# Row numbers one chunk ahead, gathers one by one among GpSimd's products, and the store of x last in a chunk

**Trace summary.** How to read it: one execution, slowest core, us unless ns; L and a number is a source line. 1 busy time by engine, 2 the same in 40 slices (tenths; PEclk the granted TensorE clock), 3 DMA queues, 4 the chain that set the end, 5 groups by cost and what they waited for, 6 DMA issues and landing times.

```text
span 654.7 us, 7691 instructions
## 1 busy us (share of the span) xinstructions
PE 614.7 (94%) x1949; PEld 365.3 (56%) x1949; DVE 545.0 (83%) x495; ACT 300.4 (46%) x347; POOL 485.2 (74%) x331
## 2 busy tenths in 40 slices
PE   0765999999999999999999999999999999999998
PEld 0223655456565656556665656565566656565553
DVE  0444986998989898998989898989989899989881
ACT  0322453635455454536355454645364554534333
POOL 6757798989988888979898888889788864802120
PEclk9986999999999999999999999999999999999999
DMA  7689598796969789696969698785959595947500
GB/s 226 157 215 261 153 253 247 184 243 157 259 138 256 193 201 244 160 249 140 257 140 258 153 234 210 203 245 147 257 137 256 143 252 153 218 104 186 135 1 0
DMA packets 101717, 124.75 MB, mean 191 GB/s; under 512 B 41531, under 2 KB 44475, under 8 KB 101446
## 3 DMA queue, kind: packets, MB, share of 16 engines
q1 hardware_dynamic: 96582, 123.29, 72.7%
q0 software_dynamic: 5120, 1.29, 1.6%
HBM read 121.55 MB, written 2.98 MB: 190 GB/s over the span
## 4 chain that ended last, share of the span: by engine, by line
PE 76%; POOL 14%; issue 4%; DMA 2%; SPq 2%; DVE 1%; ACT 1%; POOLq 0%; ACTq 0%
PE acc L712 35%; PE acc L688 29%; PE acc L670 10%; POOL emb L412 6%; POOL hl L257 3%; POOL z L249 3%; POOL hlb L430 2%; PE zs L784 1%; DMA xrep<-xT 1%; SPq L320 1%; DMA emb<-table,rows_sb 1%; SPq L342 1%; PE zs L732 1%; DVE zs L507 1%; DVE zf L507 1%
## 5 line engine op out<-in xcount | busy, mean ns | idle before, releaser
L688 PE MATMUL acc<-hl,w_sb 128*128 128x512 f32 (+1 forms) x640 | 244.1, 498 | 1.4 <-ACT hl L832 1.4
L507 DVE TENSOR_TENSOR zf<-xrep,h 128x1024 f32<-128x1024 f32 x160 | 193.8, 1211 | 48.0 <-ACT h L802 30.7
L832 ACT CAST hl<-zs 128x1024 fp32r<-128x1024 f32 x112 | 113.6, 1014 | 185.0 <-DVE zs L507 146.1
L412 POOL DMA_INDIRECT emb<-table,rows_sb x160 | 156.1, 976 | 55.4 <-issue 41.4
L688 PEld LDWEIGHTS acc<-hl,w_sb 128*128 128x128 f32 (+1 forms) x640 | 120.7, 190 | 106.1 <-issue 78.5
L712 PE MATMUL acc<-zf,w1f_sb 128*128 128x512 f32 x320 | 154.5, 606 | 13.1 <-DVE zf L507 13.1
L430 POOL TENSOR_TENSOR hlb<-zb,hlb 128x1024 fp32r<-128x1024 f32 x48 | 114.1, 2377 | 68.2 <-ACT hlb L825 67.9
L712 PE MATMUL acc<-zf,w2f_sb 128*128 128x512 f32 x320 | 150.8, 593 | 1.1 <-DVE zf L507 1.0
L535 DVE TENSOR_TENSOR hl<-zs,hl 128x1024 fp32r<-128x1024 f32 x112 | 136.3, 1217 | 17.6 <-ACT hl L832 17.5
L507 DVE TENSOR_TENSOR zs<-xrep,h 128x1024 f32<-128x1024 f32 x112 | 136.8, 1222 | 0.0
L257 POOL TENSOR_TENSOR hl<-z,hl 117x1024 fp32r<-117x1024 f32 (+1 forms) x57 | 120.8, 2121 | 6.6 <-ACT hl L814 6.6
(11 more groups left out here) (41 smaller groups left out, 148.7 us busy)
## 6 DMA issues: line engine op xcount, KB each, us to landing
xrep<-xT SPq DMA_DIRECT2D x304, 256.0 KB, 5.3
xb<-xT SPq DMA_DIRECT2D x112, 234.0 KB
xrep<-xT SPq DMA_DIRECT2D x32, 128.0 KB
xa<-xT SPq DMA_DIRECT2D x16, 234.0 KB
emb<-table,rows_sb POOLq DMA_INDIRECT x160
xT<-emb SPq DMA_DIRECT2D x16, 72.0 KB, 2.3
pre_dram<-xrep SPq DMA_DIRECT2D x1, 1024.0 KB, 7.7
xrep<-pre_dram SPq DMA_DIRECT2D x1, 1024.0 KB, 9.3
```

Source lines behind the costliest of these rows:

```text
L412: pool.indirect_dma_start(out=emb[0:n, q, g, :], out_offset=None, in_=table, in_offset=bass.IndirectOffsetOnAxis(ap=rows_sb[0:n, q, g:g + ...
L507: dve.tensor_tensor(dst, in0, h_of[layer][:].unsqueeze(1).to_broadcast([P, H, CN]), ALU.mult).then_inc(made, 1)
L688: mm = pe.matmul(bank[:], w[0:rows, part_w, g, u, :], parts[0:rows, part_z, u, :], start=False, stop=(stop and u == H - 1))
L832: act.copy(hl[:, made[0] % HL_RING, 0], zs[:, made[0] % 2]).then_inc(hi_made, 1)
```

**Timings so far.**

| what | before |
|---|---|
| time, median of 3 runs | 657.67 us |
| the profiled execution, its span | 656.5 us, 654.7 us |
| busy: TensorE, VectorE, GpSimd, ScalarE | 94%, 83%, 74%, 46% |
| chain that ended last: TensorE, GpSimd, issue | 76%, 14%, 4% |
| 57 to 93 us: TensorE, GpSimd busy, of 36.00 us | 35.69, 29.05 us |
| 93 to 144 us: TensorE, GpSimd busy, of 51.00 us | 47.82, 45.73 us |
| 288 to 324 us: TensorE, GpSimd busy, of 36.00 us | 36.00, 30.88 us |
| gathers (160 of them), busy, mean | 156.1 us, 976 ns |
| DMA engines, share of the span by SyncE's queue | 72.7% |

**Reference program.**

```python
e = jnp.stack([tbl_0[ids[:, 0]], ..., tbl_38[ids[:, 38]]], axis=1)   # 512 x 39 x 16
h = x = e
for i, (W, b) in enumerate(zip([W0, W1, W2], [b0, b1, b2])):
    z = jnp.einsum('bfd,bgd->bfgd', x, h)              # all products of a field and a feature
    cur = relu(jnp.einsum('bfgd,fgl->bld', z, Wr) + b[None, :, None])
    if i != 2:
        h, direct = cur[:, :64], cur[:, 64:]
    else:
        direct = cur
    outs.append(direct)
z = jnp.concatenate(outs, axis=1).sum(-1)
h = jnp.concatenate([z, dense_ctx], axis=1)
h = jnp.maximum(h @ W_top1 + b_top1, 0.0)
h = jnp.maximum(h @ W_top2 + b_top2, 0.0)
y = h @ W_top3
```

**Change tried.** Row numbers (id plus the table's first row) of the first three chunks are made by one operation into a buffer of their own; those of a later chunk are made a chunk ahead, after the low half of group 3 of layer 2, so that no gather waits for them. Of a chunk's ten gathers three still stand ahead of layer 1's low half and two behind it; the other five stand one by one behind GpSimd's next five products and low halves. (The heading's seven are those two and these five.) In SyncE's queue the store of x stands behind all loads of xrep of its chunk, where it stood between the first two groups and the last three.

```diff
+        rows_first = sb("rows_first", [P, 3, NG], I32)
...
-                    load_xrep(i1, q1, early)
+                    load_xrep(i1, q1, range(NG1))
                     if stores[q]:
                         store_x(i3, q3)
-                    load_xrep(i1, q1, late)
...
+            def make_rows(i, q):
+                if not known(i, 1):
+                    pool.wait_ge(gathered[q], i * (NG * 16))
+                pool.tensor_tensor(rows_sb[:, q, :], ids_sb[:, bass.ds((i * 2 + q) * NG, NG)],
+                                   bases_sb[:], ALU.add).then_inc(rows_ready, 1)
+
             def begin_gather(i, q):
                 if not known(i, 0):
                     pool.wait_ge(xT_written[q], i * (3 * 16))
-                pool.tensor_tensor(rows_sb[:, q, :], ids_sb[:, bass.ds((i * 2 + q) * NG, NG)],
-                                   bases_sb[:], ALU.add).then_inc(rows_ready, 1)
-                pool.wait_ge(rows_ready, i * 2 + (q + 1))
                 pool.sem_inc(gathers_begun, 1)
+                pool.wait_ge(rows_ready, 1 if known(i * 2 + q, 0, 1, 2) else i * 2 + (q - 1))
+                pool.sem_inc(gathers_begun, 1)
...
             pool.wait_ge(ids_in, 32)
+            pool.tensor_tensor(rows_first[:], ids_sb[:, 0:3 * NG].rearrange("p (c g) -> p c g", g=NG),
+                               bases_sb[:].unsqueeze(1).to_broadcast([P, 3, NG]), ALU.add).then_inc(rows_ready, 1)
             for c in range(3):
                 begin_gather(c // 2, c % 2)
-                gather(c % 2, range(NG))
+                gather(c % 2, range(NG), rows_first[:, c, :])
+            make_rows(1, 1)
...
                         begin_gather(1, 1)
                         gather(1, range(NG))
+                        make_rows(2, 0)
...
+                    def gather_next(n0, n1):
+                        if gathers:
+                            gather(1 - q, range(n0, n1))
+
                     if gathers:
                         begin_gather(i + 1 + q, 1 - q)
-                        gather(1 - q, range(0, 3))
+                    gather_next(0, 3)
                     if not known(c, 1):
                         rest_b(1, c, 1)
-                    if gathers:
-                        gather(1 - q, range(3, NG))
+                    gather_next(3, 5)
...
                     else:
                         if not last:
                             product(c + 2, 1)
+                            gather_next(5, 6)
                             rest0(pool, c + 2, 0)
+                            gather_next(6, 7)
                         rest_b(2, c, 1)
                         if not last:
+                            gather_next(7, 8)
                             product(c + 2, 2)
+                            gather_next(8, 9)
                             rest0(pool, c + 2, 1)
+                            gather_next(9, NG)
                         rest_b(2, c, 3)
+                    if gathers and not known(c, CHUNKS - 4):
+                        make_rows(i + 2, q)
                     if not last:
                         product(c + 2, 3)
                         rest0(pool, c + 2, 2)
```

More of the change, by code:

```diff
@@ L342, in load_xrep @@
                             sp.dma_start(xrep[p0:p0 + n, slot, u, :], src).then_inc(xrep_loaded[slot], 16)
-            early, late = range(DOUBLE), range(DOUBLE, NG1)
             store_x(0, 0)
@@ L402, in begin_gather, with gather @@
                     pool.wait_ge(xT_written[q], i * (3 * 16))
-                pool.tensor_tensor(rows_sb[:, q, :], ids_sb[:, bass.ds((i * 2 + q) * NG, NG)],
-                                   bases_sb[:], ALU.add).then_inc(rows_ready, 1)
-                pool.wait_ge(rows_ready, i * 2 + (q + 1))
                 pool.sem_inc(gathers_begun, 1)
-            def gather(q, gathers):
+                pool.wait_ge(rows_ready, 1 if known(i * 2 + q, 0, 1, 2) else i * 2 + (q - 1))
+                pool.sem_inc(gathers_begun, 1)
+            def gather(q, gathers, rows=None):
+                rows = rows_sb[:, q, :] if rows is None else rows
                 for g in gathers:
@@ L413, in gather @@
                         out=emb[0:n, q, g, :], out_offset=None, in_=table,
-                        in_offset=bass.IndirectOffsetOnAxis(ap=rows_sb[0:n, q, g:g + 1], axis=0),
+                        in_offset=bass.IndirectOffsetOnAxis(ap=rows[0:n, g:g + 1], axis=0),
                     ).then_inc(gathered[q], 16)
```

**Predicted.** The prediction took TensorE to bound the kernel without a gap from about 144 us, 36.17 us a chunk. It summed -2 (start), +11 (stall) and +2 (store) as +11 us, giving 668.5 us, range 654 to 678.

**Effect.** Slower: a run takes 8.4% more time than it did.

| what | measured |
|---|---|
| time after, median of 4 runs | 712.85 us (709.45 to 716.21) |
| time before, beside them | 657.84 us (656.75 to 658.11) |
| ratio | 1.0839, 95% interval 1.0786 to 1.0892 |
| the profiled execution, its span | 716.21 us, 714.4 us |
| one chunk in the middle (mean of nine, by the stores of x) | 40.46 us, before 36.17 us by TensorE |

The page's chain of work that ended last, of the kernel after, as shares of the span. Before, TensorE had 76% of it.

A forecast was written before the change was run, and what follows sets the result against it.

The forecast's parts named there:

- GpSimd's saving of about 1 us a chunk: GpSimd's wait for row numbers and the operation ahead of it, removed: about 1 us a chunk, slack in the steady part.
- The 2 us that the prediction gave the start: First gathers and chunks 0 to 1, where GpSimd is on the chain: 2 us gained without the row-number wait.
- -2, 11 and 2: Start's gain, TensorE's stall for the second low half, and the store's later place, in us; summed as +11.
- its way to the other side: Passes needing the second low half come later, the stall vanishes, a start gain of 4 us remains: 653.5 us; faster 0.18.
- the second low half of layer 2 comes late behind three gathers and TensorE stalls for it, 11 us: Low half ends 2.65 us later behind gathers 7 to 9; TensorE stalls 1.0 us in some 11 chunks.
- may add up to 0.5 us a chunk, 2 us in the likeliest case: Store of x moved later, delaying x0: up to 0.5 us a chunk, 2 us in all likeliest.
- near 331 us, just when VectorE and GpSimd want it: x0's landing after its load starts near 319 instead of 313.68 us, at the time both engines need it.
- 3.7 us from the start of the store to the load of x0: SyncE's queue: last gather ends near 311.6 us, lands 3.7 us later, x0's load starts near 319 us.

**Why the prediction was right in direction and wrong in size.**

**The main cause.** The change closes a lap, from a gather through the store of x and the load of x0 to the product that stands ahead of the next chunk's gathers, and this lap, 40.46 us a chunk against TensorE's 36.17, sets the time; over some 11 chunks that is 47 of the 55 us. The measured 712.85 us were forecast as 668.5, between 654 and 678. Moving the store alone gave 679.0 us from 658.13, row numbers ahead alone 657.55; with both of these and the gathers put back 684.67; with the gathers spread and the store in its old place 787.01. Neither of the two moves is harmless, and each lengthens the way from the gathers to x0.

**Right: TensorE has no slack, and GpSimd's saving of about 1 us a chunk buys nothing there.** With the row numbers alone nothing moved beyond the noise (ratio 0.9984, 0.9967 to 1.0001). The 2 us that the prediction gave the start are at most part of a 0.6 us difference, and in the changed kernel the stretch ahead of the fifth load of x0 got 16 us longer. (The prediction's terms, -2, 11 and 2, come to 668.7 us and not 668.5, and its way to the other side took 4 us from the start where the sum took 2.)

**Mechanism right, but not what counted: the second low half of layer 2 comes late behind three gathers and TensorE stalls for it, 11 us.** In the changed kernel TensorE does stall 2.35 us ahead of the six passes that need it. But with that low half put back ahead of the three gathers TensorE didn't idle there any more, and the kernel took 722.43 us, more and not less: TensorE waits inside a lap that others set. With three multiplies in place of those gathers the kernel took 668.17 us, 10.5 us more than before; but from 290 to 375 us its chain of waits ran through the store, x0 and VectorE and not through TensorE. What the stall would cost by itself is not shown.

**The step that failed: the store's move "may add up to 0.5 us a chunk, 2 us in the likeliest case".** The path was the right one, a later last gather, a later store, a later x0, but the term was mis-sized: the store's move alone cost 20.9 us, and the lap that it helps to close some 47. Two durations were shorter in the stretch of the kernel before that the prediction took its dates from. The last gather was stored 4.63 us after its issue there (3.6 to 5.0 in the other chunks of the middle), where SyncE's queue had nothing to issue meanwhile; in the changed kernel, with its landing among the xrep loads, it took 7.43 us (5.9 to 7.7 in the others), 2.8 us more. And GpSimd's first product of x0 took 2.43 us, where it takes 3.36 now that it begins together with VectorE's product of the same x0 (324.56 and 324.42 us). Together these are some 3.7 of the 4.29 us that a chunk takes longer; the rest is about half a microsecond, as large as the figure that was forecast for the whole term. Behind it stands a manner of reckoning: x0's arrival "near 331 us, just when VectorE and GpSimd want it" was set against fixed dates. VectorE made its product at 328.56 us in the kernel before, and GpSimd, with five gathers moved behind its product, now came to it 6.22 us before x0. And as those five gathers stand behind the product that waits for x0, a late x0 makes the next chunk's gathers late and thus the next x0. In such a lap nothing is caught up; its length is the time of a chunk.

**The store's part by itself.** The prediction's sum had 3.7 us from the start of the store to the load of x0. With the store's move alone, behind 13 xrep loads, this took 5.7 to 6.9 us in the middle, as its writes landed 3.9 to 5.2 us after the last issue. In the changed kernel the store starts later, after the loads, and they landed after 1.9 us; there it is the last gather that lands late. Before the change the load of x0 came 14.33 us behind the store, and SyncE waited for the writes only twice, 3.2 us in all; with the move alone it waited 15 times, 59.9 us in all. A landing that nobody waited for became a step of the chain.

**What to carry to other kernels.**

When transfers are moved later, follow the data round until it comes back to the instruction that you moved: if it does, add up the whole lap, landings included, and compare it with the time of a chunk, rather than asking whether one arrival meets one date. Take a landing time from a stretch as loaded as the one it moves into, and look for landings that nobody waits for today and someone will tomorrow. Before filling idle time of an engine that isn't the bottleneck, check what its last transfer releases.

**What the runs showed of the hardware.**

A gather's landing depends on what SyncE's queue moves at the time: from the last gather's issue to the store that waits for it 7.43 us where it was issued 1.3 us before the last xrep load was out, 5.80 us where it was 1.1 us behind that, and 4.63 us where it was 2.3 us behind. With the gathers spread as changed and only the store put back, GpSimd's order is the same, SyncE's queue had issued nothing for 18.6 us, and it was 2.48 us (324.62 to 327.10 us). The Trainium skill, DMA: Bandwidth & Descriptors, section Issuing engines are not separate DMA queues, says that transfers run on the same 16 DMA engines and interleave, whichever engine started them; the trace agrees.

GpSimd's product of 117 x 1024 took 3.36 us where it ran beside VectorE's product of the same x0, which reads both operands from SBUF, and 2.40 us beside VectorE's other products, which read one from PSUM. The Trainium skill, GPSIMD Engine Reference, section Key points, names contention of the two engines where a VectorE instruction has two SBUF inputs; the trace agrees, with about 1 us here.

TensorE's clock answers to the stall: of the kernel after, three stretches, one behind the other (engines' busy time, granted clock, DMA share, GB/s):

```profile
288.00:305.00 17.00, 14.66 (x46) 8.26 (x44) 15.49 (x15) 9.59 (x11) 16.30 (x11) 1.00 0.75 179
305.00:312.00 7.00, 6.99 (x17) 4.17 (x18) 7.00 (x7) 3.27 (x4) 6.53 (x6) 0.76 0.55 109
312.00:329.00 17.00, 17.00 (x61) 11.22 (x60) 11.39 (x12) 6.07 (x7) 9.85 (x7) 1.00 0.73 205
```

After it had idled 2.35 us, TensorE had a mean of 0.76, that is in part 1.2 GHz, and then 2.4 GHz again; its six passes took 2.39 us there, against 1.66 us where the stall was 0.75 us, in the kernel with three multiplies in place of gathers. As the lap doesn't run through TensorE, this should have cost nothing here; no run tests it by itself.
